# MLP of slots 0 to 2 inside slot 3's attention, gelu table fetched and given back, late loads on SyncE

## What was changed

The MLP's steps get a `gelu` step per set of slots. That of slots 0 to 2 needs only slot 2's normalised rows and the ternary weights; behind its four H rounds stands `exp_back`, which loads the exp table again, and between the two the scheduler lets ScalarE take no exp. Slot 3's `gelu` still needs the last `take`. ScalarE's exp table is loaded at the very start by a one-column activation, and the four late loads are issued by SyncE instead of ScalarE. Round O waits for each H eviction where it needs it. The scheduler's costs and priorities have new values, so that the order of all engines changes.

```diff
-CHAIN = {"exp": 600, "values": 300, "max": 700}
+CHAIN = {"exp": 600, "values": 500, "max": 700}
...
-DMA_TIME, DMA_ISSUE = 2100, 600
+DMA_TIME, DMA_ISSUE = 1800, 600
...
+    if name == "H" and arg[0] != MLP_SLOTS[0]:
+        return [r("XT3", mlp_slots(arg[0])[-1]), p("ternary", (0, 3)), p("gelu", arg[0])]
+    if name == "exp_back":
+        return [r("H", (arg, FK - 1))]
...
     if name == "H":
-        return [r("XT3", mlp_slots(arg[0])[-1]), p("ternary", (0, 3)), p("gelu")]
+        return [p("gelu", arg[0])]
+    if name == "gelu":
+        last = mlp_slots(arg)[-1]
+        return [r("XT3", last), p("ternary", (0, 3))] if arg == MLP_SLOTS[0] else [(("take", len(GROUPS) - 1), 0)]
...
-        chains += [[("round", "H", (first, k)) for k in range(FK)] + [x for s in mlp_slots(first) for x in (("round", "O", s), ("part", "norm4", s))]]
+        back = [("part", "exp_back", first)] if first == MLP_SLOTS[0] else []
+        chains += [[("part", "gelu", first)] + [("round", "H", (first, k)) for k in range(FK)] + back + [x for s in mlp_slots(first) for x in (("round", "O", s), ("part", "norm4", s))]]
...
+        able = [x for x in able if not (gelu_table and x[1][0] == "exp" and x[2] == 1)]
...
 BONUS = {
-    "X": 200000, "F": 5000, "ternary": 20000, "XT": 5000, "Z": 5000, "split": 60000, "WVO": 10000, "abs": -100000, "V1":
-    5000, "norm1": 10000, "KS": 20000, "A": 60000, "FF": 5000, "norm2": 10000, "Y": 10000, "V": 5000, "norm4": 200000,
-    "norm3": -100000, "lo": 200000, "heads": -5000, "SUM": -5000, "gelu": 10000, "QX": 60000, "A1": -20000, "XT3": -100000,
-    "own": -10000, "rot": 60000,
+    "X": 200000, "F": 60000, "ternary": 5000, "XT": 5000, "Z": 5000, "split": 60000, "WVO": 10000, "abs": 5000, "V1": 5000, "norm1": -20000,
+    "KS": 20000, "A": 60000, "FF": 5000, "norm2": -5000, "Y": 9000, "V": 5000, "norm4": 200000, "norm3": 0, "lo": 200000, "heads": -5000,
+    "SUM": -5000, "gelu": 10000, "QX": 60000, "A1": 0, "XT3": 0, "own": -10000, "rot": 60000, "take": 20000, "Q": -8000, "hi": 40000,
 }
-HOLDS = 200000
+HOLDS = 20000
...
             sp.dma_start(xT[:, 512:], xT_d[:, 512:]).then_inc(in_x1, 16)
+            sp.wait_ge(in_A0, 16)
+            sp.dma_start(packB[:, :], packB_d).then_inc(in_B, 16)
+            sp.dma_start(xr[:, :, :], xr_d.rearrange("(t p) d -> p t d", p=P)).then_inc(in_xr, 16)
+            sp.dma_start(rope[:, :, :, :], rope_d).then_inc(in_rope, 16)
+            sp.dma_start(b2[:, :], b2_d.rearrange("(a n) -> a n", a=1).to_broadcast([P, D])).then_inc(in_b2, 16)
...
-                    pe.wait_ge(*freed("H", (mlp_first(arg), FK - 1)))
-                    pe.wait_ge(*freed("H", (mlp_first(arg), FK - 2)))
                     for k in range(FK):
+                        pe.wait_ge(*freed("H", (mlp_first(arg), k)))
...
-            act.wait_ge(in_A0, 16)
-            act.dma_start(packB[:, :], packB_d).then_inc(in_B, 16)
-            act.dma_start(xr[:, :, :], xr_d.rearrange("(t p) d -> p t d", p=P)).then_inc(in_xr, 16)
-            act.dma_start(rope[:, :, :, :], rope_d).then_inc(in_rope, 16)
-            act.dma_start(b2[:, :], b2_d.rearrange("(a n) -> a n", a=1).to_broadcast([P, D])).then_inc(in_b2, 16)
+            act.wait_ge(warm_ready, 1)
+            act.activation(table[:, :], scratch[:, 0, 0:1], ACT.Exp)
...
+                elif a[0] == "exp_back":
+
+                    act.activation(table[:, :], minus_half[:, 0:1], ACT.Exp)
```

More of the change, by code:

```diff
@@ L152 @@
 HANDOFF = 200
-CHAIN = {"exp": 600, "values": 300, "max": 700}
+CHAIN = {"exp": 600, "values": 500, "max": 700}
 LANDS = {"WQ": 4900, "K": 5000, "V": 8000, "WVO": 14000, "rhs": 14000, "abs": 14000, "QD": 5000, "Q": 5000}
-DMA_TIME, DMA_ISSUE = 2100, 600
+DMA_TIME, DMA_ISSUE = 1800, 600
 WARM_UP = 12
 COST = {
-    "WQ": (("pe", 800), ("dve", 200)), "K": (("pe", 860), ("act", 480), ("dve", 600)), "QD": (("pe", 870), ("act", 480), ("dve", 600)),
-    "V": (("pe", 1200), ("act", 480)), "WVO": (("pe", 590), ("dve", 330)), "RHS": (("pe", 60), ("dve", 130)),
-    "RSB": (("pe", 220), ("dve", 200)), "SUM": (("pe", 110), ("dve", 340)), "X": (("pe", 110), ("act", 160)),
[5 rows of a table removed]
-    "own": (("pool", 1000),), "rot": (("pool", 950),), "hi": (("act", 370),), "lo": (("dve", 470),), "heads": (("pool", 1000),), "heads_hi": (("pool", 1000),), "gelu": (("act", 1350),),
-    "split": (("dve", 480),), "norm1": (("dve", 2560),), "norm2": (("dve", 260),), "norm3": (("dve", 260), ("pool", 420)),
-    "norm4": (("dve", 260),), "rhs": (("dve", 2040),), "abs": (("act", 960),), "ternary": (("pool", 1500),),
+    "WQ": (('pe', 800), ('dve', 200)), "K": (('pe', 860), ('act', 480), ('dve', 600)), "QD": (('pe', 870), ('act', 480), ('dve', 600)),
+    "V": (('pe', 1200), ('act', 480)), "WVO": (('pe', 590), ('dve', 330)), "RHS": (('pe', 60), ('dve', 195)),
[5 rows of a table added]
+    "own": (('pool', 1000),), "rot": (('pool', 855),), "hi": (('act', 370),), "lo": (('dve', 587),), "heads": (('pool', 1000),),
+    "heads_hi": (('pool', 1250),), "gelu": (('act', 1350),), "exp_back": (('act', 1350),), "split": (('dve', 480),),
+    "norm1": (('dve', 2304),), "norm2": (('dve', 260),), "norm3": (('dve', 260), ('pool', 420)), "norm4": (('dve', 260),),
+    "rhs": (('dve', 2040),), "abs": (('act', 960),), "ternary": (('pool', 1500),),
 }
@@ L238, in needs_of @@
     if name == "H":
-        return [r("XT3", mlp_slots(arg[0])[-1]), p("ternary", (0, 3)), p("gelu")]
+        return [p("gelu", arg[0])]
+    if name == "gelu":
+        last = mlp_slots(arg)[-1]
+        return [r("XT3", last), p("ternary", (0, 3))] if arg == MLP_SLOTS[0] else [(("take", len(GROUPS) - 1), 0)]
     return {
-        "Q": lambda: [r("WQ", arg)], "QD": lambda: [r("WQ", arg[0])], "gelu": lambda: [(("take", len(GROUPS) - 1), 0)], "RHS": lambda: [p("rhs")], "SUM": lambda: [p("abs")], "ternary": lambda: [r("SUM")],
+        "Q": lambda: [r("WQ", arg)], "QD": lambda: [r("WQ", arg[0])], "RHS": lambda: [p("rhs")], "SUM": lambda: [p("abs")], "ternary": lambda: [r("SUM")],
         "X": lambda: [p("split", arg)] + ([moved("X", arg - MROW_RING)] if arg >= MROW_RING else []),
@@ L268, in engine_orders @@
     for first in sorted({mlp_first(s) for s in range(PAIRS)}):
-        chains += [[("round", "H", (first, k)) for k in range(FK)] + [x for s in mlp_slots(first) for x in (("round", "O", s), ("part", "norm4", s))]]
+        back = [("part", "exp_back", first)] if first == MLP_SLOTS[0] else []
+        chains += [[("part", "gelu", first)] + [("round", "H", (first, k)) for k in range(FK)] + back + [x for s in mlp_slots(first) for x in (("round", "O", s), ("part", "norm4", s))]]
     chains += [[("exp", e) for e in range(NE)], [("values", v) for v in range(NV)], [("max", m) for m in range(NM)]]
     chains += [[x for k in range(len(BATCHES)) for x in (("part", "split", k), ("round", "X", k), ("move", "X", k))]]
-    chains += [[("part", "rhs", 0), ("round", "RHS", 0), ("round", "RSB", 0)], [("part", "gelu", 0)],
+    chains += [[("part", "rhs", 0), ("round", "RHS", 0), ("round", "RSB", 0)],
                [("part", "abs", 0), ("round", "SUM", 0), *(("part", "ternary", (k, n)) for k in range(2) for n in range(4))]]
@@ L297, in engine_orders @@
     heads, banks, held = [0] * len(chains), [], {}
+    gelu_table = False
     line = {}
@@ L337, in engine_orders @@
         _, step, n, k = max((x for x in able if stages(x[1])[x[2]][0] == engine and x[0] <= now), key=lambda x: urgency(x[1], x[2]))
+        if step[:2] == ("part", "gelu"):
+            gelu_table = True
+        if step[:2] == ("part", "exp_back"):
+            gelu_table = False
         parts = stages(step)
```

## The computation

```python
x = L0_attn_x                                             # (4, 1024, 128), f32
x = _layernorm(x + _L0_attn_ref(x, ...))                  # 8 heads, 2 kv heads, low-rank K/V (32), causal
x = _layernorm(x + _L0_ffn_ref(x, L0_ffn_rhs))            # int8 quantised matmul with a 128x128 matrix
x = _layernorm(x + _L1_attn_ref(x, W_KQV, W_O))           # 16 heads of 8, rope, causal
x = _layernorm(x + _L1_ffn_ref(x, W1, b1, W2, b2))        # MLP 128 -> 512 -> 128
...
    h = jnp.einsum('bsd,fd->bsf', x, _ternary(W1)) + b1
    h = jax.nn.gelu(h, approximate=False)
    out = jnp.einsum('bsf,df->bsd', h, _ternary(W2)) + b2
```

## Where the time went without the edit

| what | before |
|---|---|
| median of 3 runs | 251.0 us (250.36 to 252.67) |
| the profiled execution's own time | 250.52 us |
| its span on the slowest core (core 1) | 248.8 us (cores: 243.5 to 248.8) |
| busy: PE, VectorE (DVE), ScalarE (ACT), GpSimd (POOL) | 223.5, 172.8, 120.4, 77.9 us |
| the chain that ended last, by engine | PE 59%, DVE 19%, issue 7%, POOL 7%, ACT 3%, ACTq 3%, DMA 2% |
| load of packB: issue to landing | 12.8 us |
| load of rope: issue to landing | 17.7 us |
| TensorE's granted clock, mean of the slowest core | 0.933 |
| granted clock in 10:20, 60:80, 180:200, 240:249 us | 0.70, 0.74, 0.83, 0.50 |

### Profiler output for the unedited kernel

How to read it: one execution, slowest core, us unless ns; L and a number is a source line. 1 busy time by engine, 2 the same in 40 slices (tenths; PEclk the granted TensorE clock), 3 DMA queues, 4 the chain that set the end, 5 groups by cost and what they waited for, 6 DMA issues and landing times.

```text
span 248.8 us, 4763 instructions; the slowest of 8 cores (243.5 to 248.8 us)
## 1 busy us (share of the span) xinstructions
PE 223.5 (90%) x1524; PEld 130.5 (52%) x1524; DVE 172.8 (69%) x571; ACT 120.4 (48%) x237; POOL 77.9 (31%) x131
## 2 busy tenths in 40 slices
PE   7588789996999999899999999999699999996963
PEld 3365445572448445475356447567456565553552
DVE  0166999889669989969877869999528777510242
ACT  0225443444145356426535537665355777787420
POOL 8200110499421162811361323334541111121132
PEclk9968999999579999999999999999958999999975
DMA  6994004320000000132132132200023100000000
GB/s 164 269 118 178 3 15 105 76 67 3 3 0 0 4 11 1 33 83 67 33 78 66 34 79 55 61 1 3 8 76 79 36 1 3 4 3 0 0 21 21
DMA packets 9783, 11.57 MB, mean 47 GB/s; under 512 B 2450, under 2 KB 7442, under 8 KB 9490
## 3 DMA queue, kind: packets, MB, share of 16 engines
q1 hardware_dynamic: 8192, 7.91, 12.4%
q10 hardware_dynamic: 1472, 3.15, 5.4%
q0 software_dynamic: 96, 0.23, 0.6%
HBM read 4.59 MB, written 0.26 MB: 20 GB/s over the span
## 4 chain that ended last, share of the span: by engine, by line
PE 59%; DVE 19%; issue 7%; POOL 7%; ACT 3%; ACTq 3%; DMA 2%; POOLq 0%; DVEq 0%
PE ps_st L769 13%; PE ps_s L753 12%; PE ps_acc L719 9%; PE ps_acc L711 8%; DVE scratch L1186 4%; PE ps_pt L699 2%; DVE mx L1189 2%; PE ps_pt L693 2%; PE ps_pt L641 2%; DMA packA<-packA_in 2%; ACTq L795 2%; DVE x L1009 1%; POOL tern L969 1%; POOL tern L967 1%; PE ps_pt L614 1%
## 5 line engine op out<-in xcount | busy, mean ns | idle before, releaser
L804 ACT ACTIVATE probs<-ps_st 128x512 f32<-128x512 f32 x152 | 85.1, 597 | 51.6 <-PE ps_st L769 51.1
L1186 DVE CUSTOM_DVE_ANT_0 scratch<-ps_s,causal 128x256 f32<-128x256 f32 (+3 forms) x128 | 63.6, 518 | 10.3 <-PE ps_s L753 8.8
L908 POOL TENSOR_SCALAR_AFFINE_SELECT probs<-probs 128x512 f32<-128x512 f32 (+1 forms) x40 | 22.0, 554 | 96.1 <-ACT probs L804 95.4
L1189 DVE TENSOR_REDUCE mx<-ps_s 128x1 f32<-128x512 f32 x64 | 43.9, 686 | 9.4 <-PE ps_s L753 9.3
L753 PE MATMUL ps_s<-KT,queries 96*128 96x512 f32 (+2 forms) x96 | 35.9, 432 | 2.2 <-DVE mx L1189 1.0
L719 PE MATMUL ps_acc<-probs,V 128*64 128x512 f32 x128 | 36.1, 646 | 1.7 <-POOL probs L908 1.7
L753 PE MATMUL ps_s<-KF,queries 100*128 100x512 f32 (+1 forms) x96 | 34.8, 402 | 0.4 <-DVE mx L1186 0.3
L769 PE MATMUL ps_st<-queries,KF 102*128 102x512 f32 x80 | 33.8, 461 | 0.7 <-DMA queries<-mrow 0.6
L769 PE MATMUL ps_st<-queries,KT 98*128 98x512 f32 x72 | 29.6, 440 | 0.8 <-DMA queries<-mrow 0.8
L753 PEld LDWEIGHTS ps_s<-KT,queries 96*128 96x128 f32 x96 | 18.2, 203 | 16.2 <-DVE mx L1186 7.8
L711 PE MATMUL ps_acc<-probs,V 128*9 128x128 f32 x640 | 25.6, 281 | 1.1 <-POOL probs L908 1.1
(11 more groups left out here) (143 smaller groups left out, 272.1 us busy)
## 6 DMA issues: line engine op xcount, KB each, us to landing
queries<-QHLm SPq DMA_DIRECT2D x48, 64.0 KB, 2.0
queries<-QHL SPq DMA_DIRECT2D x24, 64.0 KB, 2.0
KF<-QHL SPq DMA_DIRECT2D x48, 32.0 KB, 1.9
packB<-packB_in ACTq DMA_DIRECT2D x1, 1477.0 KB, 12.8
rope<-rope_in ACTq DMA_DIRECT2D x1, 1024.0 KB, 17.7
xT<-xT_in SPq DMA_DIRECT2D x2, 256.0 KB, 5.5
xr<-xr_in ACTq DMA_DIRECT2D x1, 512.0 KB, 15.6
packA<-packA_in SPq DMA_DIRECT2D x1, 368.0 KB, 3.9
```

The source lines that it names most:

```text
L804: act.activation(probs[:, e % PROBS_RING, :], ps_st[e % ST_RING][:, :], ACT.Exp, scale=SCALE[GROUPS[E_STEPS[e][0]][0]]).then_inc(st_free, 1)
L908: return pool.affine_select(out=view, in_=view, compare_op=ALU.is_ge, fill=0.0, base=0, pattern=[[0, heads], [1, P]], channel_multiplier=-1)
L1186: dve.tensor_tensor_reduce(out=scratch[:, m % 2, 0:w], in0=src, in1=(causal0, causal1)[l][:, 512 - w:512], scale=1.0, scalar=LOWEST, op0=A ...
L1189: dve.reduce_max(dst, src, axis=AX.X).then_inc(s_free, 1)
```

## Measured

Faster: a run takes 3.4% less time than it did.

The kernel takes 242.88 us (median of 4 runs, 242.69 to 243.21), against 251.25 us for the kernel before in the runs beside it. The ratio is 0.9663 with a 95% interval of 0.9615 to 0.971, so 3.4% or 8.4 us less. Some executions have cores at a lower granted clock and take longer; medians here are over all runs, ratios over those without it, so that a time and its ratio need not agree exactly. The profiled execution's slowest core has a span of 240.8 us; all cores lie between 237.5 and 240.8, where they lay between 243.5 and 248.8.

The account below looks back on a forecast made before the run. Bounds: ScalarE at the start, TensorE in slot 3's attention, slot 3's serial path with other slots' MLP in the tail. Sum -4.8 + 1 - 4.6 + 5 + 1 = -2.4, extended to about -3.5: 247.5 us, range 242 to 251.5.

Parts of the forecast that it names:

- The start (loads issued by SyncE, exp table loaded early): Start of the kernel, bound by ScalarE: first K eviction from 12.3 to about 8.5 us, minus 3.8; TensorE's clock perhaps minus 1.
- 1 given back at the load packB: Start: orders meet packB, which lands 12.8 us after its issue, so part of the gain returns, plus 1.
- The further 1.1 us: Beyond the sum of -2.4: a bit more where the earlier start keeps TensorE fed, giving about -3.5.
- The tail behind the last attention: Tail: loses H rounds ahead of Z (2.6 us) and slot 2's O (about 2 us), minus 4.6; slot 3's chain stays.
- The MLP's work moved into slot 3's attention: Slot 3's attention, TensorE full: H rounds up to 3.10 us, three O's another 3.0, some filling gaps; plus 5.
- the two table switches: ScalarE, with under 5 us free in 20: 1.28 us each, partly bridged by max and values steps; plus 1.
- The new constants I take as zero, with an error of some 3 us: Scheduler constants, hence the order of all engines: taken as zero effect, error some 3 us.

## Afterwards

### Why the prediction missed the size

The forecast was 247.5 us, 3.5 less than 251.0; measured were 8.4 less. The time lay inside the range, and the kernel got faster as forecast, but the size was less than half of what was measured, and the direction owes something to luck: the start and the MLP's move, which the forecast was built on, come to 1.2 us less by sum (4.1 less and 2.9 more, each measured alone) and not to 3.5. **The main cause of the outcome is the new scheduler constants, which the prediction set to zero: alone they gain 7.1 us (ratio 0.9716, interval 0.964 to 0.9792).**

- *The start (loads issued by SyncE, exp table loaded early): minus 3.8 for the earlier first eviction of K, minus 1 for the clock, 1 given back at the load packB. Right in sum, not in its parts.* With this alone the ratio is 0.9838 (247.63 us), so 4.1 us less against 3.8 forecast. The first K eviction went from 12.3 to 8.3 us. But up to the first take (the eviction of an attention group's sum), where the lead is 3.8 us as a mean over the cores (43.7 to 39.9), only 1.8 us of it is less idle time of TensorE, and 2.0 us is less halved clock. In the whole change ScalarE waits 3.2 us for packB on the profiled core and 2.8 as a mean, against 1 forecast; on that core the granted clock rose from 0.70 to 1.00 between 10 and 20 us and fell from 0.98 to 0.83 between 20 and 40. The further 1.1 us that the forecast takes off where an earlier start keeps TensorE fed came from no row, and no run shows it.
- *The tail behind the last attention, shorter by the MLP of slots 0 to 2, minus 4.6: right.* It got 5.2 us shorter (20.6 to 15.4 on the profiled core). Slot 3's own serial path stayed: TensorE idles 8.5 us in the tail before and after, as a mean over the cores.
- *The MLP's work moved into slot 3's attention, plus 5, and the two table switches, plus 1: right in kind, a little small.* The stretch between the last two takes grew by 7.3 us on the profiled core. As a mean over the cores, against the kernel with the new start and constants but the MLP behind the last attention (239.62 us, ratio 0.9558), it has 5.3 us more TensorE work, 0.8 more idle time, and 1.1 more lost at the halved clock. So the move as a whole was forecast at plus 1.4 and cost 2.9 when made alone (ratio 1.0116, interval 1.0087 to 1.0144). The work that left the tail came back one for one on an engine that is busy nearly all the time; the tail became 5.0 us shorter, with 5.1 us less TensorE work in it and no less idle time.
- *"The new constants I take as zero, with an error of some 3 us": this step failed; they gave 7.1 us.* A change of a scheduler's priorities was treated as noise about zero, though the profile before showed a place where there was something to win. Its chain of waits ran from 47.8 to 62.5 us through GpSimd, through the passes that make the MLP weights ternary, and TensorE waited 1.68 us for the masks behind them and then ran four matmuls at the halved clock, in 1.97 us instead of 1.08. These passes are needed only by the MLP, which began at 230 us.

How the constants win was tested. With the passes cut to one of 512 columns, so that they take nearly no time, the old orders gain 4.2 us and the new ones no more than the noise. The gap between the two falls from 7.1 to about 2.1 us (with an error of 2.5), and, where the mean span over the cores is taken in place of the slowest core, by 3.3 us. So some 3 to 5 of the 7 us are collisions with the passes. But the place of the passes in GpSimd's list is not enough: the kernel before with the passes alone moved to where the new kernel has them took 253.7 us, 3.3 more, since VectorE, in its old order, then idled 4.79 us for statistics behind the passes, and TensorE 4.52 us behind VectorE. With all the passes put together behind the statistics of a later step it took 255.5 us (ratio 1.0165). The new constants move the lists of all engines together, and VectorE waits 0.33 us at the same point. What makes the other 2 to 4 us is open; the traces show that 1.1 us of it is idle time of TensorE saved ahead of slot 2's take.

On the table switch the Trainium skill, page "ScalarE: Activation LUTs", section "What ACT_TABLE_LOAD costs", gives 1283 ns for the load and 1380 ns for a drain, 2.66 us for each switch. The trace here agrees with the load, 1.28 us, but not with the drain: behind the load at 213.82, which ends at 215.10, the next activation runs at 215.11, takes 0.20 us, and the load had followed the last exp within 0.1 us. The measurement decides: a switch costs ScalarE some 1.5 us here. The rule of the Trainium skill, same page, section "Table sets: the hidden batching unit", to do all calls of one set before those of another, agrees with the MLP's move, which broke it once and cost 2.9 us. But the loads are the smaller part of that: in the whole change, as a mean over the cores, 0.8 us is more idle time of TensorE in the stretch with the switches, and 1.4 us is more halved clock there and in the tail.

### What to carry to other kernels

Moving work from a tail to a full engine wins only what the tail loses in idle time; count the receiving engine's work first, and here nearly all that left the tail was such work (5.1 us, with the idle time of the tail unchanged at 8.5 us). New priorities in a static scheduler are a change of their own, to be looked for in the chain of waits: what there runs long, ahead of others, and is needed late. Lists of in-order engines fit one another, so that one of them moved alone may only carry the wait to another engine, as in the two kernels where only GpSimd's list was changed (ratios 1.0132 and 1.0165).

### What the hardware showed that was not expected

A halved clock came with idle stretches of TensorE here and outlasted them. In the kernel before the profiled core has it for 6.8 us from 14.1 us, behind 3.79 us of waiting, and for 10.2 us from 61.9 us, at the end of the 1.68 us at the masks, and the other cores have it at both places too, for 3.4 to 10.2 us; the mean loss over the cores is 11.0 us, as half of the matmul time under it, and 5.0 us in the kernel with the new start and constants but the MLP at the end. So a wait that is taken away can give back more than its length: with the passes cut, 2.4 us of idle time went between the first and the third take, and 2.9 us of halved clock with it.

VectorE slows down beside GpSimd's passes. In the kernel before with the passes moved, the two normalising instructions at 73.59 us, with GpSimd in a pass from 73.44 to 74.71, take 1.46 us together; the median of one is 0.34 us. A pair of runs shows that it is the passes. With the new constants alone, and then with the passes also cut to one column, the same pair stands in the timelines as

```profile
72.37 1.48 DVE L1008 TENSOR_SCALAR x<-r,mv,rstd 128x128 f32<-128x128 f32 x2 [0.32 <-POOL rstd L932]
```

and

```profile
72.04 0.59 DVE L1008 TENSOR_SCALAR x<-r,mv,rstd 128x128 f32<-128x128 f32 x2
```

so 0.9 us less. The Trainium skill, page "SBUF — State Buffer", section "Who interferes with whom", says that the two engines share a port pair as an exclusive lock, that an instruction of this kind (`tensor_scalar`) can need it, and that the second to issue then blocks until the first is done. These rows agree with it; that the port is the way in which the passes hold VectorE up is not shown by them.

The issue of the load behind the large ones is slow on whichever engine has it: 3.73 us for rope and 1.63 for b2 on ScalarE, 1.85 and 4.59 on SyncE. The time is lost to the engine that issues, and SyncE had it to spare: its next issue stands at 22.34 us.
